# Tokens transposed before their quantisation scale is known, in a gated cross-attention and feed-forward kernel

## The diff under test

Two things are changed.

Known rows (tiles 0 to 13) get their reciprocal standard deviation during the last group, and ScalarE normalises them without a scale, in place, between the square roots that it makes for the last two tiles. TensorE transposes six of the eight pairs into six PSUM banks before the maximum is known. Once the scale is known, the transposed values are rounded from PSUM to int16: two pairs by VectorE, six by ScalarE, which for those six also makes a float copy; the low parts of the six are subtracted by GpSimd instead of VectorE. The extremes of the gate are taken over two pieces in one reduction. The residual loads wait for the last transpose instead of the last rounding.

And the gate chunks that VectorE rounds itself are 3 and 7 instead of 3 and 11, so that both are of the kept chunks (2, 3, 6, 7); the second is rounded ahead of chunk 5's product instead of chunk 10's.

```diff
@@ -283,10 +283,10 @@
         early.close()
         stack[0] = ffn
         tpi = sb("tpi", [P, 4, CH], I16)
-        xi = sb("xi", [P, 2, 2, D], I16)
         early = ExitStack()
         stack[0] = early
-        xf = sb("xf", [P, 2, 2, D])
+        xi = sb("xi", [P, 4, KD, TG], I16)
+        xnlast = sb("xnlast", [P, 2, D])
         early.close()
         stack[0] = ffn
         yout = sb("yout", [P, 2, 2, D])
@@ -303,6 +303,8 @@
         pt_bank, pv_bank = bank[4], bank[5]
         unit_bank = [bank[6], bank[7]]
 
+        x_bank = [bank[i] for i in (2, 3, 4, 5, 1, 6, 7, 1)]
+
 
 
         stage_in = [sem(f"stage_in{i}") for i in range(NST)]
@@ -397,6 +400,10 @@
                 return bk[:, :]
             return bk[:, :].rearrange("p (a s) -> p a s", s=2 * P)
 
+        def xfloat(t):
+
+            return tsg[:, t % 4, :].rearrange("p (k s) -> p k s", k=KD)
+
         def gate_piece(n):
 
             return gate[:, n % KI, n // KI * HC:(n // KI + 1) * HC]
@@ -427,7 +434,7 @@
 
         def gate_by_vector(q):
 
-            return q in (3, NCH - 1)
+            return q in (3, 7)
 
         def gate_rounded(engine, q):
             vector = gate_by_vector(q)
@@ -524,7 +531,7 @@
             sp.wait_ge(x2_ready, NG + 1)
             sp.dma_start(x2_t[:, (NG - 1) * GB:, :], x2all[:, (NG - 1) * GB:, :]).then_inc(x2_out, 16)
             sp.wait_ge(x2_out, 16 * NG)
-            sp.wait_ge(xi_ready, NT // 2 - 1)
+            sp.wait_ge(xt_done, NT // 2)
 
             def load_residual(t):
                 sp.dma_start(xres[:, t % 2, :, :], x2_t[:, 2 * t:2 * t + 2, :]).then_inc(xres_ld[t % 2], 16)
@@ -720,24 +727,32 @@
                 nc.tensor.transpose(bank[0][:, 0:P], small[:, 0:1].to_broadcast([P, P]), ident[:, :]).then_inc(gm_1, 1)
 
             def x_transposes(t):
-                pe.wait_ge(xf_ready, t + 1)
-                if t >= 2:
-                    pe.wait_ge(xt_lo, t - 1)
+                last_pair = t == NT // 2 - 1
+                pe.wait_ge(xn2_ready, t + 1)
+                if t == 5:
+                    pe.wait_ge(x2_ready, NG)
+                if last_pair:
+                    pe.wait_ge(xi_scalar, 3)
                 for k in range(KD):
                     for b in range(2):
-                        last = nc.tensor.transpose(unit_bank[t % 2][:, (2 * k + b) * P:(2 * k + b + 1) * P],
-                                                   xf[:, t % 2, b, k * P:(k + 1) * P], ident[:, :])
+                        src = xnlast[:, b, k * P:(k + 1) * P] if last_pair else x2all[:, 2 * t + b, k * P:(k + 1) * P]
+                        last = nc.tensor.transpose(x_bank[t][:, (2 * k + b) * P:(2 * k + b + 1) * P], src, ident[:, :])
                 last.then_inc(xt_done, 1)
 
+            for t in range(NT // 2 - 2):
+                x_transposes(t)
             global_max(0)
-            for t in range(2):
-                x_transposes(t)
             for m in range(2):
                 for tg in range(4):
                     for j in range(KI):
                         n = (m * 4 + tg) * KI + j
                         if m == 0 and j == 0:
-                            pe.wait_ge(xt_lo, 2 * tg + 2)
+                            if tg:
+                                pe.wait_ge(xt_lo_pool, 2 * tg)
+                            else:
+                                pe.wait_ge(xt_lo, 2)
+                        if n in (2, 3):
+                            pe.wait_ge(xi_scalar, n - 1)
                         bk = bank[2 + n % 4]
                         if n >= 4:
                             pe.wait_ge(gu_out, n - 3)
@@ -747,13 +762,11 @@
                                           xT[w][:, k, tg * 512:(tg + 1) * 512],
                                           start=(k == 0 and i == 0), stop=(k == KD - 1 and i == len(TERMS) - 1))
                         last.then_inc(gu_done, 1)
-                        if m == 0 and tg == 0 and j in (1, 3):
-                            x_transposes(2 + j // 2)
                         if m == 1 and tg == 0 and j == 1:
                             global_max(1)
-                    if m == 0 and tg < 2:
-                        x_transposes(2 * tg + 4)
-                        x_transposes(2 * tg + 5)
+                    if m == 0 and tg == 0:
+                        x_transposes(NT // 2 - 2)
+                        x_transposes(NT // 2 - 1)
             for n in range(2, 5):
                 global_max(n)
             def down(tg, t, j):
@@ -869,21 +882,56 @@
 
 
             nc.scalar.activation(spare[:, :], ident[:, 0:1], ACT.Sqrt)
-            for k in range(3):
+            known = NT - GB
+
+            def root(k):
                 act.wait_ge(root_in, k + 1)
-                var, out_root = (rs3[:, 1, :], rs3[:, 2, :]) if k == 2 else (rs[:, 5, k:k + 1], rs[:, 6, k:k + 1])
+                if k in (0, 3):
+                    cols = slice(0, known) if k == 0 else slice(known, NT)
+                    var, out_root = rs3[:, 1, cols], rs3[:, 2, cols]
+                else:
+                    var, out_root = rs[:, 5, k - 1:k], rs[:, 6, k - 1:k]
                 nc.scalar.activation(out_root, var, ACT.Sqrt).then_inc(root_out, 1)
 
-            def x_float(t):
-                act.wait_ge(xi_ready if t else xi_first, max(t, 1))
-                if t >= 2:
-                    act.wait_ge(xt_done, t - 1)
-                high(xf[:, t % 2, :, :], xi[:, t % 2, :, :]).then_inc(xf_ready, 1)
+            def x_normalise(t):
+                last_pair = t == NT // 2 - 1
+                if t == 0:
+                    act.wait_ge(x2all_in, 16)
+                if t == 0 or last_pair:
+                    act.wait_ge(xaffine, 2 if last_pair else 1)
+                for b in range(2):
+                    n = 2 * t + b
+                    last = nc.scalar.activation(xnlast[:, b, :] if last_pair else x2all[:, n, :], x2all[:, n, :],
+                                                ACT.Identity, bias=fa[:, 3, n:n + 1], scale=rs3[:, 0, n:n + 1])
+                last.then_inc(xn2_ready, 1)
+
+            root(0)
+            x_normalise(0)
+            root(1)
+            for t in range(1, 4):
+                x_normalise(t)
+            root(2)
+            for t in range(4, 6):
+                x_normalise(t)
+            root(3)
+            x_normalise(6)
+
+            def x_integers(t):
+                act.wait_ge(xt_done, t + 1)
+                if t in (4, 5):
+                    act.wait_ge(xt_lo, t - 3)
+                elif t > 5:
+                    act.wait_ge(xt_lo_pool, t - 5)
+                high(xi[:, t % 4, :, :], x_bank[t][:, :].rearrange("p (k s) -> p k s", k=KD),
+                     small[:, 5:6]).then_inc(xi_scalar, 1)
 
             def x_high(t):
-                act.wait_ge(xt_done, t + 1)
-                high(xT[0][:, :, t * TG:(t + 1) * TG],
-                     unit_bank[t % 2][:, :].rearrange("p (k s) -> p k s", k=KD)).then_inc(xt_hi, 1)
+                if t < 2:
+                    act.wait_ge(xi_vector, t + 1)
+                else:
+                    act.wait_ge(xi_scalar, t - 1)
+                    high(xfloat(t), xi[:, t % 4, :, :])
+                high(xT[0][:, :, t * TG:(t + 1) * TG], xi[:, t % 4, :, :]).then_inc(xt_hi, 1)
 
             def gu(m, n):
                 tg, j = n // KI, n % KI
@@ -892,21 +940,20 @@
                 nc.scalar.activation((gate, up)[m][:, j, tg * 512:(tg + 1) * 512], bank[2 + q % 4][:, :],
                                      act_copy).then_inc(gu_out, 1)
 
-            x_float(0)
-            for t in range(1, 3):
-                x_float(t)
-                x_high(t - 1)
-            x_float(3)
-            for tg in range(4):
-                for j in range(KI):
-                    gu(0, tg * KI + j)
-                    if tg == 0 and j in (1, 3):
-                        x_high(2 + j // 2)
-                    if tg < 2 and j in (2, 4):
-                        x_float(2 * tg + 3 + j // 2)
-                if tg < 2:
-                    x_high(2 * tg + 4)
-                    x_high(2 * tg + 5)
+            x_high(0)
+            x_high(1)
+            x_integers(2)
+            x_integers(3)
+            x_high(2)
+            x_high(3)
+            for n in range(4 * KI):
+                gu(0, n)
+                if n in (1, 2, 7, 8):
+                    t = {1: 4, 2: 5, 7: 6, 8: 7}[n]
+                    x_integers(t)
+                    x_high(t)
+                if n == 3:
+                    x_normalise(NT // 2 - 1)
 
             act.wait_ge(gu_out, 1)
             nc.scalar.activation(spare[:, :], small[:, 4:5], ACT.Sigmoid)
@@ on VectorE: the helpers link, root_start, root_end and last_range only move ahead of group()
+            def root_columns(cols):
+                return [rs3[:, i, cols] for i in range(3)]
+
+            def x_offsets(cols):
+
+                V.scalar_tensor_tensor(out=fa[:, 3, cols], in0=mean_var[:, cols, 0], scalar=-1.0,
```

(120 more changed lines are left out.)

## The computation

```python
def act_qdq(x):
    qmax = 2.0 ** (ACT_BITS - 1) - 1.0
    scale = jnp.maximum(jnp.max(jnp.abs(x)) / qmax, 1e-12)
    return jnp.clip(jnp.round(x / scale), -qmax - 1.0, qmax) * scale
...
x = act_qdq(x)                                    # x: layer norm of (16*128, 256) tokens
up = act_qdq(x @ lpbq_dequant(w_up).T)            # w_up, w_gate: (768, 256)
gate = act_qdq(x @ lpbq_dequant(w_gate).T)
sig = fixed_qdq_u16(jax.nn.sigmoid(gate))
gate = act_qdq(gate * sig)
o = act_qdq(gate * up)
return o @ lpbq_dequant(w_down).T                 # w_down: (256, 768)
...
x = x + jnp.tanh(g_xattn[0]) * _L0_xattn_ref(_layernorm(x, axis=-1), ctx_2048, ...)
x = x + jnp.tanh(g_ffn[0]) * _L0_ffn_ref(_layernorm(x, axis=-1), ...)
```

## Baseline

| what | value |
|---|---|
| time, median of three runs | 591.79 us (590.91 to 591.95) |
| the profiled execution's own time, and its span | 594.23 us, 592.1 us |
| TensorE, VectorE, ScalarE, GpSimd busy | 88%, 69%, 50%, 21% |

### Profiler output for the unedited kernel

How to read it: one execution, slowest core, us unless ns; L and a number is a source line. 1 busy time by engine, 2 the same in 40 slices (tenths; PEclk the granted TensorE clock), 3 DMA queues, 4 the chain that set the end, 5 groups by cost and what they waited for, 6 DMA issues and landing times. The chain is left out here.

```text
span 592.1 us, 10973 instructions
## 1 busy us (share of the span) xinstructions
PE 522.1 (88%) x3921; PEld 455.9 (77%) x3921; DVE 410.9 (69%) x1080; ACT 298.1 (50%) x859; POOL 123.4 (21%) x137
## 2 busy tenths in 40 slices
PE   2999999999999999999999999998738999900798
PEld 2888889888988988888898898886527888700698
DVE  4679844755674574576457458758676998999896
ACT  2734622543443353264335336426515559989992
POOL 3001310220231031022013012212223008940000
PEclk9999999999999999999999999999967999955699
DMA  7922001100110110110011001004000100010033
GB/s 248 359 105 73 1 1 54 37 2 19 35 35 0 53 35 0 53 35 0 0 53 35 0 2 37 2 1 159 2 18 1 38 0 1 0 35 1 1 106 107
DMA packets 18478, 25.86 MB, mean 44 GB/s; under 512 B 1216, under 2 KB 15808, under 8 KB 18448
## 3 DMA queue, kind: packets, MB, share of 16 engines
q1 hardware_dynamic: 18192, 25.17, 12.7%
q0 software_dynamic: 256, 0.30, 0.3%
HBM read 21.27 MB, written 4.19 MB: 43 GB/s over the span
## 5 line engine op out<-in xcount | busy, mean ns | idle before, releaser
L805 ACT ACTIVATE probs<-bank,nmax 128x129 f32<-128x129 f32 x256 | 90.7, 367 | 118.0 <-DVE nmax L1133 117.8
L1552 POOL TENSOR_TENSOR probs<-probs,rinv 128x512 f32<-128x512 f32 x64 | 66.6, 1041 | 338.8 <-DVE rinv L1141 338.8
L608 PE MATMUL bank<-wv,ctxT 128*128 128x512 f32 x384 | 94.3, 397 | 0.0
L600 PE MATMUL bank<-ctxT,wk 128*128 128x256 f32 x672 | 88.9, 282 | 0.0
L600 PEld LDWEIGHTS bank<-ctxT,wk 128*128 128x128 f32 x672 | 83.6, 188 | 0.0
L608 PEld LDWEIGHTS bank<-wv,ctxT 128*128 128x128 f32 x384 | 70.5, 188 | 16.9 <-issue 1.2
L1145 DVE COPY pT<-bank 128x512 f32<-128x512 f32 x64 | 43.7, 683 | 20.8 <-PE bank L671 18.7
L786 ACT ACTIVATE oT<-bank 128x256 fp32r<-128x256 f32 x64 | 24.7, 385 | 60.0 <-PE bank L680 60.0
L600 PE MATMUL bank<-xnT,wq 128*128 128x256 f32 x336 | 54.7, 298 | 0.0
L805 ACT ACTIVATION_READ_ACCUMULATOR probs<-bank,nmax 128x1 f32 x256 | 52.0, 203 | 0.0
L600 PEld LDWEIGHTS bank<-xnT,wq 128*128 128x128 f32 x336 | 43.2, 188 | 7.2 <-issue 1.2
(11 more groups left out here) (170 smaller groups left out, 814.6 us busy)
## 6 DMA issues: line engine op xcount, KB each, us to landing
craw<-in_ctx SPq DMA_DIRECT2D x8, 512.0 KB, 3.3
stage<-in_L_xattn_Wkv SPq DMA_DIRECT2D x8, 512.0 KB, 12.6
xa<-in_x SPq DMA_DIRECT2D x8, 256.0 KB, 2.7
xr<-in_x SPq DMA_DIRECT2D x8, 256.0 KB, 2.8
x_scratch<-y SPq DMA_DIRECT2D x7, 256.0 KB, 2.1
x2all<-x_scratch SPq DMA_DIRECT2D x1, 1792.0 KB, 7.8
xres<-x_scratch SPq DMA_DIRECT2D x6, 256.0 KB, 2.9
out<-yout SPq DMA_DIRECT2D x6, 256.0 KB, 2.2
```

Source lines behind the costliest of these rows:

```text
L600: last = mm(bk[:, n * TG:(n + 1) * TG], wt[a][:, k, f], act_t[b][:, k, :], start=(k == 0 and i == 0), stop=(k == kk - 1 and i == len(TERMS ...
L608: last = mm(bk[:, :], ctxT[a][:, k, b * S:(b + 1) * S], wv[w][:, k, h * 512:(h + 1) * 512], start=(k == 0 and i == 0), stop=(k == KC - 1 a ...
L805: last = nc.scalar.activation(probs[:, c % 2, u, 0:NK], score_bank[c % 2][h][:, b * QW:b * QW + NK], ACT.Exp, bias=nmax[:, c % 2, u:u + 1] ...
L1552: G.tensor_tensor(probs[:, c % 2, :, 0:S], probs[:, c % 2, :, 0:S], rinv[:, c % 2, :].rearrange("p (u o) -> p u o", o=1).to_broadcast([P, ...
```

## Expected

It took the kernel before, from the last group's statistics to the gate's scale, as a serial chain, then bound by TensorE; -2.5 - 1.9 + 1.1 = -3.3 us gave 588.4 us, range 586.2 to 590.4.

## On the chip

Change in run time: -0.44%.

The changed kernel takes 589.79 us (median of 11 runs, 587.44 to 592.15) against 591.95 us of the kernel before (11 runs beside it, 590.55 to 593.77): ratio 0.9956, 95% interval 0.9941 to 0.9972, so it is faster by 0.44%, or about 2.6 us (1.7 to 3.5). The two medians alone are 2.16 us apart, which the interval holds too. Its profiled execution took 590.23 us with a span of 588.2 us, against a span of 592.1 before.

What follows compares the result with a forecast made beforehand.

Steps and rivals of the forecast that it cites:

- ScalarE's longer queue: Gate stage: ScalarE's three added operations for each of six pairs fit into its idle time without a stall.
- the rounding behind the scale: Behind the first scale's reciprocal: two roundings from PSUM at 0.6 us each, the first ahead of everything.
- The chain: From the first scale's reciprocal to the first gate product: about 3.1 us instead of 5.66, so 2.5 us less.
- The gate stage: TensorE sets the pace at 1.38 us a unit; four of six transpose sets leave with their hand-overs, 1.9 us less.
- The roots: Rival's case: ScalarE's longer queue holds up a square root, as one way to TensorE stalling some 4.5 us.
- the stall of 4.5 us: Rival: ScalarE's queue delays a root or the freeing of gate banks, TensorE stalls; about 593 us, chance of slower 0.04.
- The first two units stay cold: Start of the gate stage: twelve products still take 5.49 us, as TensorE does little before them.
- The paired reductions: End of the gate stage: last reductions grow from 0.68 to about 1.2 us each, ahead of the scale's transpose; 1.1 us back.
- What lies behind the second scale keeps its length: Everything behind the gate's scale was to take as long as before, so no gain or loss there.
- The moved rounding of a gate chunk: Behind the gate's scale: it only changes its place in a VectorE queue of the same length.

Runs made afterwards that it cites:

- a second kernel with the same work up to there: The changed kernel with gate chunks 3 and 11 instead of 3 and 7 rounded by VectorE, at their old places: 589.36 us, ratio 0.9948.

## Afterwards

### Why the prediction was right

The prediction was 588.4 us, 3.3 to 3.4 us under the kernel before, with a range of 586.2 to 590.4; measured was 589.79 us, and about 2.6 us less (1.7 to 3.5) by the ratio. The main cause of the gain is that the normalisation and the transposes of the tokens no longer stand behind the first scale: from the scale's reciprocal to the first gate product the kernel before took 5.66 us and the changed one 3.12 us. The other part is four transpose sets fewer between the gate products (a set is the four transposes of one pair of token tiles). Two steps were off. The forecast put ScalarE's longer queue at nothing, and it cost about 0.5 us of the gate stage; that is most of what the forecast promised too much. And the rounding behind the scale was put at 0.6 us and held the next operation for 0.78, which did not show in the sum.

- **The chain, forecast 2.5 us less.** Measured 2.54 us less, and 3.12 us in each of four profiles of kernels with the change. Its parts were forecast less well than their sum: the high part started 0.78 us behind the first rounding (440.39 to 441.17 us), where 0.6 had been put for it, and hand-overs that the forecast did not list are in the 3.12 us too. With this part kept and four of the transpose sets put back into the gate stage, the kernel took 590.29 us, still 0.25% (0.08 to 0.42) or 1.5 us under the kernel before; 2.54 us from the chain less 1.06 us for the paired reductions, told below, are 1.48 us.
- **The gate stage, forecast 1.9 us less for four sets.** The sets are worth that: one costs 0.45 to 0.48 us, four 1.8 to 1.9 us. (In the kernel before, with idle transposes added only ahead of the stage, the stretch from the second to the last gate copy holds six sets and takes 32.67 us; with four sets put back into the changed kernel, one of them ahead of that stretch, it holds five and takes 32.19 us.) But between those copies the changed kernel is only 1.35 us faster than that profile (31.32 us), and 1.61 us faster than the first profile of the kernel before (32.93 us), where one set still met the low clock. What is missing is the wait told next.
- **ScalarE's longer queue, forecast to hold nothing up.** This step was wrong. The last pair is normalised in the gate stage, and ScalarE comes to it late: it rounds and splits two pairs and copies two gate banks first and is done at 454.16 us; TensorE starts the pair's transposes at 454.21. From the first of the eight transposes to the next gate product are 1.29 us, 0.79 in the kernel before: 0.50 us lost, and 0.48 and 0.24 us in two other profiles with the same queue. The forecast had counted ScalarE's operations into its idle time without looking at which of them stands ahead of TensorE. No run moved that normalisation; that it stands in the way is read from the traces. The roots, the other thing that the queue could have held up, came in time: each of the last two found ScalarE idle, and the one ahead of them came 0.19 us behind its input, as before. Of the stall of 4.5 us that the forecast named as the way to a slower kernel, 0.5 us came about. GpSimd's subtractions took 1.3 us each and delayed no product.
- **The first two units stay cold.** They did: at the first product every profile grants half the clock. In the profile of the changed kernel the clock rose early and these units took 0.74 us less than before, but in a second kernel with the same work up to there they took 6.13 us, exactly as before. That part of the 3.9 us between the two spans is not the change's.
- **The paired reductions, forecast to give back 1.1 us.** They did: 1.06 us more between the last gate copy and the second scale's transpose (1.82 to 2.88 us). With the gate's extremes taken of one piece at a time the stretch went back to 1.81 us and the kernel took 588.52 us. The Trainium skill's page "VectorE: DVE Perf Modes", section on the trn2 errata, gives a VectorE operation from SBUF to SBUF a fixed 58 cycles beside its elements, divided by the factor of the operation's mode, at 0.96 GHz; by that, as an estimate with a factor of 1, a reduction of 512 elements costs 0.59 us and one of 1,024 costs 1.13 us. The traces agree from start to start, 0.60 us for the single pieces and 1.14 us for the pairs; the durations in the rows are 0.68 and 1.21 us. So pairing saves some 0.03 us of VectorE's time a piece and reduction in a stage where nothing waits for VectorE, and nearly doubles the length of the last two, which are on the path.
- **What lies behind the second scale keeps its length.** From its transpose to the first down product it is 66.01 us before and 65.98 after. The moved rounding of a gate chunk shows no effect: the stretch that holds it took 22.11 us before, after, and with the rounding alone put back.

With the stage taken against the profile of the kernel before in which the clock rose earlier, the sum is -2.54 - 1.35 + 1.06 = -2.83 us; against the other one it is -3.09 us. The forecast of -3.3 lacked the 0.5 us of ScalarE's queue. A further 0.16 us can be read ahead of the reciprocal: from the transposes of feed-forward weights at 404.58 us to the reciprocal the kernel before took 35.37 us, and the three changed kernels whose clock stayed full there took 35.20 to 35.23 us. Most of it lies behind the last square root, where the chain now handles 2 columns instead of 16: 3.02 to 3.03 us from that root to the reciprocal instead of 3.15 to 3.16. The measured gain, with its interval of 1.7 to 3.5 us, holds all these sums and does not tell them apart; the terms rest on the rows of the profiles.

### What to carry to other kernels

When a quantisation scale is one factor for a whole tensor, everything that commutes with it (normalisation, transposes) can run while its maximum is still being found; count the operations that leave the way from the reciprocal to the first product, for that is what such a move earns. The work that is moved is not free because its new engine has idle time: look where in that engine's queue each operation stands, and whether a busier engine waits for it; here one normalisation behind ScalarE's other work held TensorE for 0.5 us. Reductions made longer to save instructions should stay short at the end of the stage, where the last one feeds a chain: here pairs saved time of VectorE that nothing waited for and cost 1.07 us at the end. And a difference in one stretch of two profiles is only the change's if a second profile of the same work repeats it.

### What the runs showed of the hardware that was not expected

TensorE's clock fell and rose at other places in profiles of the same work. In the kernel after, it was already reduced between 420 and 425 us, in the last attention group:

```profile
420.00:425.00 5.00, 3.13 (x24) 0.82 0.00 0
425.00:430.00 5.00, 4.44 (x34) 0.84 0.00 0
```

In the kernel before both stretches read 1.00. Eight transposes of weights took 1.97 us there instead of 1.17, and the reciprocal came 35.96 us behind the mark used above instead of 35.20 to 35.37. So the profile of the changed kernel lost about 0.75 us here and won 0.74 us in the first two gate units. The Trainium skill's page "TensorE: Matmul & The Clock Gate", section "Part 1: The HAM clock gate", has it that the clock is halved by default, that activity releases it, and that the place where it rises differs from run to run; the profiles agree, with 5.39 and 6.13 us for the first two units of the same program part.

The 24 transposes spread over 432 to 438 us did not keep the clock up to the first product, 3.5 us of idle TensorE later in the changed kernel; nor did the idle ones in the kernel before. What would keep it up, and so save part of the two cold units (5.49 us for two, against twice 1.38 at full clock), was not tried.
